# Edge ranges from a sample of the targets; windows of edges loaded as 512-byte rows on three queues; x and the weights loaded behind them

**Profile.** The page is one execution under the profiler, slowest core; times in us unless marked ns, Lnnn a source line. Parts: engine busy times, 40 slices in busy tenths (PEclk is TensorE's granted clock), DMA queues, the critical chain, the costliest instruction groups (busy, mean ns, idle before and its releaser), DMA issues. The chain is left out here.

```text
span 1829.9 us, 43572 instructions
## 1 busy us (share of the span) xinstructions
PE 1443.3 (79%) x12367; PEld 1312.5 (72%) x12367; DVE 1358.2 (74%) x2872; ACT 944.8 (52%) x1850; POOL 542.4 (30%) x576
## 2 busy tenths in 40 slices
PE   0079976999999983699999999869999799997000
PEld 0045556999999983698888888859999799996000
DVE  3199935999999978588888888846666577777165
ACT  0012245888888863477776777553444444444000
POOL 0300020000000011488788888740000000002384
PEclk9999998999999997799999999988999899999555
DMA  4100002333332200222222222100000000002222
GB/s 114 15 0 0 0 7 102 107 107 109 107 107 107 108 24 0 106 91 93 90 91 94 92 88 93 39 1 1 0 0 0 1 0 0 0 0 47 42 66 63
DMA packets 63472, 96.65 MB, mean 53 GB/s; under 512 B 25879, under 2 KB 37678, under 8 KB 63428
## 3 DMA queue, kind: packets, MB, share of 16 engines
q1 hardware_dynamic: 55028, 92.31, 14.7%
q0 software_dynamic: 4800, 3.59, 0.9%
q10 hardware_dynamic: 3600, 0.23, 0.1%
HBM read 89.25 MB, written 6.82 MB: 52 GB/s over the span
## 5 line engine op out<-in xcount | busy, mean ns | idle before, releaser
L1085 PE MATMUL sums<-hs,kept 125*125 125x260 f32 x2500 | 387.3, 296 | 0.8 <-ACT kept L1111 0.8
L1599 POOL TENSOR_TENSOR second<-message,first 128x520 fp32r<-128x520 f32 x250 | 343.2, 1388 | 130.0 <-ACT first L1762 128.5
L1085 PEld LDWEIGHTS sums<-hs,kept 125*125 125x125 f32 x2500 | 323.2, 189 | 1.1 <-issue 1.1
L1111 ACT CAST kept<-dense 125x500 fp32r<-125x500 f32 (+1 forms) x350 | 186.0, 532 | 233.1 <-PE dense L1074 233.1
L1034 DVE TENSOR_TENSOR arena<-ids,node_pairs 128x1000 bf16<-128x1000 bf16 (+1 forms) x300 | 215.4, 761 | 93.1 <-PE dense L1074 88.3
L1382 PE MATMUL edge_rows<-hs,from_target 125*128 125x256 f32 x1250 | 280.3, 307 | 0.0
L1336 ACT ACTIVATE first<-edge_rows,scale 128x256 fp32r<-128x256 f32 x525 | 237.2, 478 | 28.1 <-PE edge_rows L1382 25.5
L1668 DVE TENSOR_TENSOR message<-edge_rows,scale 128x520 f32<-128x520 f32 (+1 forms) x325 | 215.5, 672 | 44.6 <-PE edge_rows L1864 41.0
L1289 DVE SCALAR_TENSOR_TENSOR second<-edge_rows,scale,first 128x256 fp32r<-128x256 f32 x525 | 234.9, 477 | 16.7 <-ACT first L1336 14.0
L1864 PE MATMUL edge_rows<-hs,from_target 125*128 125x260 f32 x1250 | 229.5, 305 | 1.2
L1762 ACT CAST first<-message 128x520 fp32r<-128x520 f32 x250 | 156.4, 627 | 116.6 <-DVE message L1668 114.2
(11 more groups left out here) (188 smaller groups left out, 2573.2 us busy)
## 6 DMA issues: line engine op xcount, KB each, us to landing
arena<-rows_dram SPq DMA_DIRECT2D x100, 406.2 KB
arena<-rows_dram SPq DMA_DIRECT2D x100, 375.0 KB
targets_dram<-hx SPq DMA_DIRECT2D x25, 127.0 KB
x_sb<-in_x SPq DMA_DIRECT2D x1, 3125.0 KB
out_dram<-x_sb SPq DMA_DIRECT2D x5, 625.0 KB
w_sb<-in_w SPq DMA_DIRECT2D x4, 256.0 KB
dst_w<-in_dst ACTq DMA_DIRECT2D x25, 9.0 KB, 1.7
src_w<-in_src SPq DMA_DIRECT2D x25, 9.0 KB, 1.7
```

Of the source, the lines that this page charges most:

```text
L1085: last = pe.matmul(sums[slot][:, 0:FX], kept[(slot + g) % 2][:, b, :], m["hs"][:, part, i + b, :], start=i + b == 0 and part == 0, stop=i ...
L1111: act.copy(kept[(slot + g) % 2][:, 0:n, :], dense[(slot + g) % 2][:, 0:n * P].rearrange("p (b n) -> p b n", n=P)).then_inc(block_kept, 1)
L1599: pool.tensor_tensor(second[:, p, 0:wide], message[:, p, 0:wide], first[:, p, 0:wide].bitcast(F32), ALU.subtract).then_inc(seconds, 1)
```

**Starting point.**

- time, median of 3: 1831.39 us (1830.02 to 1834.67)
- profiled execution, its own time: 1831.61 us
- its span in the trace: 1829.9 us
- TensorE (PE) busy: 1443.3 us, 79%
- VectorE (DVE) busy: 1358.2 us, 74%
- ScalarE (ACT) busy: 944.8 us, 52%
- GpSimd (POOL) busy: 542.4 us, 30%
- bytes moved by DMA: 96.65 MB, mean 53 GB/s

**Task.**

```python
edge_index = jnp.stack([src, dst])
x = _layernorm(x + _L0_gnn_ref(x, src, dst, edge_weight, L0_gnn_kernel, L0_gnn_bias), axis=-1)
x = _layernorm(x + _L1_gnn_ref(x, edge_index, L1_gnn_W, L1_gnn_a_l, L1_gnn_a_r), axis=-1)
x = _layernorm(x + _L2_gnn_ref(x, edge_index, node_vec, L2_gnn_W, L2_gnn_b), axis=-1)
x = _layernorm(x + _L3_gnn_ref(x, edge_index, L3_gnn_weight, L3_gnn_attn_l, L3_gnn_attn_r), axis=-1)
...
# layer 0: edge_row = src, edge_col = dst
h = x @ kernel
msgs = edge_vals[:, None] * h[edge_col]
agg = jax.ops.segment_sum(msgs, edge_row, num_segments=N)
return jax.nn.relu(agg + bias)
```

**Modification.**

`find_starts` takes every 25th target in place of all of them, counts those below each bound with one comparison and one reduction, and starts each window one sample (25 edges) before the place found. It loads nothing else. `build_table` loads for each tile the windows of `src`, `dst` and the weights as 18 rows of 512 bytes, an edge's place in its row being the partition it will go to; the tiles are shared among the queues of SyncE, ScalarE and GpSimd, with the loops unrolled. VectorE turns the integers to floats, TensorE transposes groups of seven tiles, and VectorE prepares them from PSUM. This is done in two parts, 14 tiles before the sort and 11 during its second tile. x, the weights and the rest are loaded by SyncE after its windows, and are waited for at the end of the sort's block. In the weighted layer, GpSimd waits for TensorE's sums in place of the products of VectorE and ScalarE.

The core of the diff:

```diff
+STEP = 25
+SAMPLES = GEN // STEP
+PARTS = ((0, 14), (14, TILES))
+TO_LOAD = {"sync": ((0, 5), (14, 18)), "scalar": ((5, 10), (18, 22)), "gpsimd": ((10, 14), (22, TILES))}
...
-def load_and_starts(nc, m, d):
+def find_starts(nc, m, d):
 
     with ExitStack() as ctx:
-        loaded = ctx.enter_context(nc.semaphore("loaded"))
         dst_in = ctx.enter_context(nc.semaphore("dst_in"))
         iotas = ctx.enter_context(nc.semaphore("iotas"))
         made = ctx.enter_context(nc.semaphore("made"))
         summed = ctx.enter_context(nc.semaphore("summed"))
         dst_i = ctx.enter_context(nc.sbuf_tensor("dst_i", [P, GEN], I32))
-        dst_f = m["arena"][0:P, 0:GEN]
-        less = m["arena"][0:P, GEN:2 * GEN]
-        below = m["arena"][0:P, 2 * GEN:2 * GEN + TILES]
+        dst_f = m["arena"][0:P, 0:SAMPLES]
+        bounds = m["arena"][0:P, 32:32 + TILES]
+        less = m["arena"][0:P, 64:64 + TILES * SAMPLES].rearrange("p (j k) -> p j k", k=SAMPLES)
+        below = m["arena"][0:P, 600:600 + TILES]
         grid = ctx.enter_context(nc.sbuf_tensor("grid", [128, 128], I32))
+        bounds_i = ctx.enter_context(nc.sbuf_tensor("bounds_i", [128, TILES], I32))
         rowi = ctx.enter_context(nc.sbuf_tensor("rowi", [128, 1], I32))
         first = ctx.enter_context(nc.sbuf_tensor("first", [1, TILES], F32))
         total = ctx.enter_context(nc.psum_tensor("total", [1, TILES], F32))
         block = ctx.enter_context(nc.Block())
-        loads = 7 + 4
 
         @block.sync
         def _(sync):
             sync.dma_start(dst_i[:, :], d["dst"].rearrange("(p c) -> p c", c=GEN)).then_inc(dst_in, 16)
-            sync.dma_start(m["x"][:, :, :], d["x"].rearrange("(t p) f -> p t f", p=P)).then_inc(loaded, 16)
-            for n, name in enumerate(("w0", "w1", "w2", "w3")):
-                sync.dma_start(m["w"][:, n, :, :], d[name].rearrange("(c k) n -> k c n", k=128)).then_inc(loaded, 16)
-            sync.dma_start(m["bias0"][:, :], d["bias0"].partition_broadcast(P)).then_inc(loaded, 16)
-            sync.dma_start(m["bias2"][:, :], d["bias2"].partition_broadcast(P)).then_inc(loaded, 16)
-            for n, name in enumerate(("al1", "ar1", "al3", "ar3")):
-                sync.dma_start(m["attn"][:, n, :], d[name].partition_broadcast(P)).then_inc(loaded, 16)
-            with nc.allow_non_contiguous_dma(reason="12.5 KB, once"):
-                sync.dma_start(m["nv"][:, :], d["nv"].rearrange("(t p) -> p t", p=P)).then_inc(loaded, 16)
-            sync.wait_ge(loaded, 16 * 12)
 
         @block.gpsimd
         def _(pool):
+            pool.iota(bounds_i[:, :], [[P, TILES]], base=0, channel_multiplier=0).then_inc(iotas, 1)
+            pool.memset(m["ones"][:, :], 1.0).then_inc(iotas, 1)
             pool.iota(grid[:, :], [[1, 128]], base=1, channel_multiplier=0).then_inc(iotas, 1)
             pool.iota(rowi[:, :], [[1, 1]], base=1, channel_multiplier=1).then_inc(iotas, 1)
-            pool.memset(m["ones"][:, :], 1.0).then_inc(iotas, 1)
             pool.memset(m["minus_half"][:, :], -0.5)
 
         @block.vector
         def _(vec):
-            vec.wait_ge(iotas, 3)
+            vec.wait_ge(iotas, 4)
+            vec.tensor_copy(bounds, bounds_i[0:P, :]).then_inc(made, 1)
             vec.tensor_copy(m["one_up"][:, :], grid[:, :]).then_inc(made, 1)
             vec.tensor_copy(m["row"][:, :], rowi[:, :]).then_inc(made, 1)
-            vec.wait_ge(made, 2)
-            vec.tensor_scalar(m["ident"][:, :], m["one_up"][:, :], m["row"][:, :], None, ALU.is_equal).then_inc(made, 1)
-            vec.tensor_scalar(m["identb"][:, :], m["one_up"][:, :], m["row"][:, :], None, ALU.is_equal).then_inc(made, 1)
-            vec.tensor_scalar(m["earlier"][:, :], m["one_up"][:, :], m["row"][:, :], None, ALU.is_gt).then_inc(made, 1)
             vec.wait_ge(dst_in, 16)
-            vec.tensor_copy(dst_f, dst_i[:, :]).then_inc(made, 1)
-
-            for j in range(TILES):
-                vec.wait_ge(made, 6 + j)
-                vec.tensor_scalar(less, dst_f, float(P * j), None, ALU.is_lt, ALU.add,
-                                  accum_out=below[:, j:j + 1]).then_inc(made, 1)
+            vec.tensor_copy(dst_f, dst_i[:, :].rearrange("p (k s) -> p k s", s=STEP)[:, :, 0]).then_inc(made, 1)
+            vec.wait_ge(made, 4)
+            vec.tensor_tensor(less, dst_f.rearrange("p (o k) -> p o k", o=1).to_broadcast([P, TILES, SAMPLES]),
+                              bounds.rearrange("p (j o) -> p j o", o=1).to_broadcast([P, TILES, SAMPLES]),
+                              ALU.is_lt).then_inc(made, 1)
+            vec.wait_ge(made, 5)
+            vec.tensor_reduce(below, less, AX.X, ALU.add).then_inc(made, 1)
+            vec.tensor_scalar(m["ident"][:, :], m["one_up"][:, :], m["row"][:, :], None, ALU.is_equal)
             vec.wait_ge(summed, 1)
-            vec.tensor_scalar(first[:, :], total[:, :], float(E - WIN), None, ALU.min).then_inc(made, 1)
-            vec.wait_ge(made, 7 + TILES)
-            vec.tensor_copy(m["starts"][:, 0:TILES], first[:, :]).then_inc(made, 1)
+            vec.tensor_scalar(first[:, :], total[:, :], float(STEP), -float(STEP), ALU.mult, ALU.add
+                              ).then_inc(made, 1)
+            vec.wait_ge(made, 7)
+            vec.tensor_scalar(m["starts"][:, 0:TILES], first[:, :], 0.0, float(E - WIN), ALU.max, ALU.min)
 
         @block.tensor
         def _(pe):
-            pe.wait_ge(made, 6 + TILES)
+            pe.wait_ge(made, 6)
             pe.matmul(total[:, :], m["ones"][0:P, 0:1], below, start=True, stop=True).then_inc(summed, 1)
 
 
...
-        src_i = sb("src_w", [128, TILES, CH], I32)
-        dst_i = sb("dst_w", [128, TILES, CH], I32)
-        starts_i = sb("starts_i", [128, TILES], I32)
+        windows = {name: sb(f"{name}_w", [7 * CH, 4, 128], dt) for name, dt in
+                   (("src", I32), ("dst", I32), ("ew", F32))}
+        as_float = {name: sb(f"{name}_f", [7 * CH, 4, 128]) for name in ("src", "dst")}
+        as_float["ew"] = windows["ew"]
         starts_f = sb("starts_f", [128, TILES])
         values = sb("values", [128, PAY, TILES, CH], BF16)
         weight = sb("weight", [128, TILES, CH])
         tile_of = sb("tile_of", [128, TILES, CH], BF16)
-        t1, t2, t3 = (sb(f"t{n}", [128, TILES, CH]) for n in (1, 2, 3))
+        t1, t2, t3, t4 = (sb(f"t{n}", [128, TILES, CH]) for n in (1, 2, 3, 4))
...
+        spare = [ctx.enter_context(nc.psum_tensor(f"spare{i}", [128, 512], F32)) for i in range(2)]
+        in_part = [CH * (stop - start) for start, stop in PARTS]
+        edges = [{"src": out[1][:, 0:in_part[0]], "dst": out[1][:, in_part[0]:2 * in_part[0]],
+                  "ew": spare[0][:, 0:in_part[0]]},
+                 {"src": spare[1][:, 0:in_part[1]], "dst": spare[1][:, in_part[1]:2 * in_part[1]],
+                  "ew": spare[0][:, in_part[0]:sum(in_part)]}]
         block = ctx.enter_context(nc.Block())
-        placed_at = []
-
-        def load_windows(eng, tile, name, landed):
-            with eng.Fori(0, TILES) as j:
-                start = eng.value_load(m["starts"][0:1, at(j)], min_val=0, max_val=E - WIN)
-                eng.dma_start(tile[:, at(j), :],
-                              d[name][bass.ds(start, WIN)].rearrange("(p o c) -> p o c", p=128, o=1)
-                              ).then_inc(landed, 16)
+        placed_at, cast_at = [], []
+
+        def load_windows(eng, name):
+            for k, (start, stop) in enumerate(TO_LOAD[name]):
+                for j in range(start, stop):
+                    group, r = divmod(j, 7)
+                    at_edge = eng.value_load(m["starts"][0:1, j:j + 1], min_val=0, max_val=E - WIN)
+                    for key in ("src", "dst", "ew"):
+                        eng.dma_start(windows[key][CH * r:CH * r + CH, group, :],
+                                      d[key][bass.ds(at_edge, WIN)].rearrange("(c p) -> c p", p=128)
+                                      ).then_inc((pool_in if name == "gpsimd" else win_in)[k], 16)
+
+        def wait_windows(eng, k):
+            by_pool = TO_LOAD["gpsimd"][k][1] - TO_LOAD["gpsimd"][k][0]
+            eng.wait_ge(win_in[k], 16 * 3 * (PARTS[k][1] - PARTS[k][0] - by_pool))
+            eng.wait_ge(pool_in[k], 16 * 3 * by_pool)
 
         @block.sync
         def _(sync):
-            load_windows(sync, src_i, "src", win_in)
+            load_windows(sync, "sync")
+            sync.dma_start(m["x"][:, :, :], d["x"].rearrange("(t p) f -> p t f", p=P)).then_inc(loaded, 16)
+            for n, name in enumerate(("w0", "w1", "w2", "w3")):
+                sync.dma_start(m["w"][:, n, :, :], d[name].rearrange("(c k) n -> k c n", k=128)).then_inc(loaded, 16)
+            sync.dma_start(m["bias0"][:, :], d["bias0"].partition_broadcast(P)).then_inc(loaded, 16)
+            sync.dma_start(m["bias2"][:, :], d["bias2"].partition_broadcast(P)).then_inc(loaded, 16)
+            for n, name in enumerate(("al1", "ar1", "al3", "ar3")):
```

(132 more changed lines are left out.)

**Estimate beforehand.** The serial opening delays the first one-hot to 93.95 us; from there VectorE is busy without a gap and everything follows in series. 1831.4 - 65 + 5 = 1771, stated as 1770 us, range 1761 to 1781.

**Outcome.** Run time went down by 3.2%.

The kernel with the change takes 1774.43 us (median of 4 runs, 1771.6 to 1776.63), the kernel before 1831.87 us beside it (1830.02 to 1834.67): a ratio of 0.9684, 95% interval 0.9665 to 0.9703. The difference of the medians is 57.4 us.

A forecast was written before the change was run, and what follows sets the result against it.

The forecast's parts named there:

- The chain that was priced before the sort: Kernel's opening: ranges near 7 us, first window load near 8, first part in at 21, first one-hot near 29, 65 earlier.
- Its 1.45 us for a load with its address: Window loading before the sort: one load with its address took about 1.45 us on SyncE, 1.5 us on GpSimd.
- The casts and transposes: Opening, after the first part lands: casts and six transposes take 3 us.
- the preparation of 14 tiles: Opening, just before the first one-hot: some 5 us, from 25 tiles taking 7.8 us.
- The other way that was named: Strongest way to a slower time: a sampled range misses an edge, slow layers run, 2000 us guessed; slower 0.02.
- The giving back: Inside the sort: casts and preparation of the other 11 tiles stand in VectorE's full stretch, costing about 5 us.
- The load of x hides behind the sort: x and the weights, all in by 47 us before, now hide behind a sort of over 100 us.
- GpSimd's other wait in the first layer: First layer: the wait has half a tile of slack, so nothing was counted for it.
- everything after the sort follows unchanged: Behind the first one-hot at 93.95 us: all follows in series, so whatever is taken off ahead should reach the end.

**Why the prediction was right, and where it was off.**

The prediction said 1770 us, 1761 to 1781; the kernel took 1774.43.

**The main cause of the measured outcome.** Before, the opening was one serial chain. The edge ranges were known at 20.8 us, but the block could not end until x, the weights and the rest were in, so VectorE stood idle for 25.58 us until the next block:

```profile
46.38 0.43 DVE L277 MEMSET arena<- 128x450 bf16 x1 [25.58 <-PEq L102]
```

Then it stood idle for 37.31 us more until the last window landed at 86.17 us, and nothing of the sort could start. The change puts the first one-hot (the sort's first step) at 27.34 us instead of 93.95, 66.6 us earlier, and nearly all of it reaches the end. By the traces, 14.1 of these 66.6 us come from finding the ranges, 25.4 from the time between the ranges and the first window load, 26.4 from the loading of the windows and 0.7 from preparing them. Four parts of the change carry this, each priced by a kernel of its own. With only the loads of x and the weights moved behind the windows, the kernel before took 1811.18 us, 21.9 less. With the full count put back into the changed kernel it took 1787.55 us, 13.1 more than the change. With an address read for each load in place of one for a tile's three it took 1791.35 us, 16.9 more. With all tiles before the sort in one part it took 1785.57 us, 11.1 more. The first price is from the kernel before and the others from the changed one, and the parts interact, so they needn't sum to 57.4; here they come to 63. What the sharing of the tiles among the three queues (before, each queue loaded one of the three arrays) and the unrolled loops are worth was not tried by itself.

**The chain that was priced before the sort was right in its steps.** Ranges were forecast near 7 us (6.7 measured), the first load near 8 (7.9), 2.2 us for a tile's three loads on SyncE (2.15 from the first tile to the second), the first part in near 21 (20.27). Its 1.45 us for a load with its address was read low, as the row gives 1.48; on GpSimd's queue a tile was put at 2.6 us and took 2.0 to 2.3, but that queue started later, and its last load, issued at 18.48 us, still ended the wait. The casts and transposes were put at 3 us and took 2.3; the preparation of 14 tiles was put at 5 and took 4.76 (22.58 to 27.34). So the one-hot came at 27.3 and not at 29, 66.6 us ahead and not 65. The other way that was named, a range that misses an edge and so the slow layers, did not come: the first layer took as long as before.

**The giving back was right.** The 11 tiles that are cast and prepared inside the sort were said to cost 5 us; the lead falls from 66.6 to 61.8 us there, 4.8. The load of x hides behind the sort, as was said, in this kernel: its last window loads run beside x as well, but nobody waits for them before 34.8 us. In the kernel with all tiles in one part, and in the one with an address read for each load, a window load that ran beside x was seen 5.2 and 5.3 us after its issue in place of 2 us, and there VectorE waited for it. In the changed kernel the split into two parts keeps this off the path.

**GpSimd's other wait in the first layer, counted as nothing, shows as nothing:** 372.2 us before, 371.8 after, from VectorE's first product there to its last. It was not tried alone, but three kernels without it took 372.1 to 373.4 us and five with it 371.8 to 374.3.

**The step that failed is that everything after the sort follows unchanged.** The prediction had whatever is won before the first one-hot reach the end. The lead is 61.7 us at the start of the first layer, 60.9 at the end of the attention layer, and 58.6 at the first sum of the layer behind it, 60 us in the traces at the end and 57.4 in the medians. The largest single loss in the traces stands in the projection behind the attention layer, whose code is the same. The waits of GpSimd there, of the kernel before and of the kernel after (engine, line waited for, us in total, times, longest):

```profile
POOL hx L490 <- POOLq L1456: 1.2, 1, 1.2
```

```profile
POOL hx L550 <- POOLq L1513: 3.3, 1, 3.3
```

GpSimd's own queue lets the first operation of that block go 2.1 us later, and TensorE, which waits for GpSimd's copy of x there, starts later by about as much (it waits 7.3 us for it in place of 5.4). The kernel before with only the ranges found from the sample, whose sort starts 0.4 us later than before, has a wait of 3.5 us there, and took 4.6 us more than the kernel before. Of eight kernels, each traced once, five have a wait of 3.3 to 3.5 us, and their stretch from the attention layer's last product to the next layer's first sum takes 59.3 to 59.6 us; in the kernel before, in the same with only the loads of x and the weights moved, and in the changed kernel with the full count back the wait is 1.0 to 1.3 us, and the stretch takes 57.1 to 58.2. The five include the sample alone, which reaches the stage within 2 us of the kernel before, and leave out the full count, which reaches it within 2 us of the changed kernel with an address read for each load. So the loss seems to go with the program and not with the time at which the stage comes.

The traces hold one pointer to the cause. They list the loads of instructions by DMA, 8 KB each. In the five traces with the long wait such a load falls inside it, some 2 us ahead of GpSimd's first operation (at 1129.4 us, with the operation at 1131.57, in the changed kernel); in the kernel before and in the same with only those loads moved none does. With the full count back one falls 0.5 us ahead of the operation and the wait is short, and the traces don't say for which engine a load is. It may be that GpSimd waits for its code there; that is not shown, and the cause stays open. The other 2 us of the sample-only kernel stay open. The profiled execution, 1771.6 us, is 2.8 us under the median, within the 5 us over which the four runs of the kernel spread, so the 57.4 us of the medians and the 60.0 of the traces differ by no more than runs do.

**The nearness of the number is in part luck.** The first one-hot came 1.6 us earlier than forecast and the sort gave back 0.2 us less, which covers a part of what was lost behind the sort and was in no term: 60 us were forecast, and the lead is 61.8 us at the end of the sort and 57.4 in the medians.

**What didn't carry the gain.** The change's words name 512-byte rows turned by TensorE. With the old rows of 72 bytes and no transposes the changed kernel took 1772.77 us, not slower than 1774.43, and its first windows landed at 19.0 us in place of 20.3. The Trainium skill, in "DMA: Bandwidth & Descriptors", under "Specifications", puts the least transfer for the full rate at 512 bytes. That rule is about the rate, and these loads are far from one: in the kernel before the whole core moved 19 GB/s from 50 to 80 us, when nothing but window loads ran. Taken by itself that rule favours the long rows; by the measurement they bring nothing.

**What to carry to other kernels.**

A step that is off the last wait of its stage is worth nothing until the last wait is moved: the same sample brought nothing alone (that kernel took 4.6 us more) and 13.1 us behind the moved loads, so price a part in the kernel in which it will stand. In a chain of small loads with computed addresses, count the address reads and issues on each queue before the bytes: three loads behind one address took 2.15 us on SyncE's queue where three with an address each take 3.8. Put bulk loads behind small ones that someone waits for; the last small load, where it ran beside x, was seen 3 us later. Splitting the work in two, so that the first part starts the next stage, hid that and the second part's loads, at the price of 4.8 us of work moved into the sort.

**What the runs showed of the hardware that was not expected.**

A bulk load on one queue delays a small one on another. GpSimd's last 9 KB window load was seen by VectorE 5.4 us after its issue with x (3125 KB) started 0.7 us before it on SyncE's queue, and 2.0 us after it with no bulk load beside it; on ScalarE's queue, in the changed kernel with an address read for each load, 3.2 us behind x, 5.3 us; in the one with all tiles in one part, 1.1 us behind x, 5.2 us. The Trainium skill, in "DMA: Bandwidth & Descriptors", under "Queues, rings and completion order", says that each DMA engine goes round the queues it has work for, a packet at a time; the traces agree that the small load gets through long before x is in (the core moved some 120 GB/s then, so by estimate 27 us for its 3.2 MB), and they show the toll, some 3 us.

With rows of 512 bytes the first load behind an address read is dearer on ScalarE's queue than the next ones, and a tile's three loads are hardly cheaper to issue there than with rows of 72 bytes. The loads of the changed kernel (ns min/median/max of one, first and last start us):

```profile
L261 ACTq DMA_DIRECT2D src_w<-in_src x9: 517/518/602, 7.8 to 26.2; - x9
...
L261 ACTq DMA_DIRECT2D dst_w<-in_dst x9: 284/284/320, 8.5 to 26.8; - x9
```

With an address read before each load, the second load costs as much as the first:

```profile
L261 ACTq DMA_DIRECT2D dst_w<-in_dst x9: 517/518/554, 9.6 to 43.6; - x9
```

The loads of the changed kernel with rows of 72 bytes, where the first is not the dearer one:

```profile
L253 ACTq DMA_DIRECT2D src_w<-in_src x9: 339/360/403, 7.9 to 24.4; - x9
...
L253 ACTq DMA_DIRECT2D dst_w<-in_dst x9: 339/394/466, 8.4 to 24.8; - x9
```

518 + 284 + 284 = 1086 ns for a tile's three long loads (the third, not shown, also took 284), 360 + 394 + 393 = 1147 for the short ones: about the same.
